# Two causal attentions with their 16 heads written out instead of looped over on the engines

## What was changed

The helper that gave an engine its five turns of three heads and the last head now calls the body 16 times, with the head's number as a constant of the program. SyncE's steps are written out likewise. The work of a head, its order on each engine, its buffers and its semaphores stay; every wait compares with a constant.

```diff
 def each_head(eng, body, turns, rest):
 
-    with eng.Fori(0, turns) as turn:
-        for r in range(3):
-            body(Head(turn, r), False)
-    for r in range(rest):
-        body(Head(turns, r), r == rest - 1)
+    for r in range(3 * turns + rest):
+        body(Head(0, r), r == 3 * turns + rest - 1)
...
             store_shift(Head(0, 0))
-            with sp.Fori(0, 4) as turn:
-                for r in range(3):
-                    step(Head(turn, r), True, False)
-            for r in range(4):
-                step(Head(4, r), 12 + r + 2 < H, 12 + r + 1 == H)
+            for r in range(H):
+                step(Head(0, r), r + 2 < H, r + 1 == H)
```

## The computation

```python
x = x + _L0_attn_a_ref(_layernorm(x), W_qkv, W_o)      # causal attention with rotary
x = x + _L0_ffn_ref(_layernorm(x), ...)
x = x + _L0_attn_b_ref(_layernorm(x), W_Q, W_K, W_V, W_O)   # causal attention
x = x + _L0_ffn_ref(_layernorm(x), ...)
...  # linear attention, gated ffn, attention over heads, gated ffn

# both causal attentions, H = 16, d_k = 16, S = 4096:
scores = jnp.einsum('bhqd,bhkd->bhqk', Q, K) / jnp.sqrt(jnp.float32(d_k))
scores = jnp.where(jnp.tril(jnp.ones((S, S), dtype=bool)), scores, -jnp.inf)
attn = jax.nn.softmax(scores, axis=-1)
out = jnp.einsum('bhqk,bhkd->bhqd', attn, V)
```

## Where the time went without the edit

| what | before |
|---|---|
| time, median of 3 runs | 6332.41 us (6327.78 to 6339.79) |
| time of the profiled execution | 6339.66 us |
| its span on the core | 6337.9 us |
| TensorE matmul busy | 5662.7 us (89%) |
| TensorE weight loads busy (overlap matmuls) | 3385.3 us (53%) |
| VectorE busy | 4182.0 us (66%) |
| ScalarE busy | 2696.5 us (43%) |
| GpSimd busy | 1260.9 us (20%) |
| instructions that the trace counts | 169186 |
| instruction queues q8 and q14 | 8.37 MB and 2.10 MB |

### One profiled run, no edit

One profiled execution on the slowest core, in us unless ns is written; L12 is line 12 of the kernel. 1 busy time (PEld: TensorE's weight loads), 2 busy tenths in 40 slices (PEclk: granted clock), 3 DMA queues, 4 the chain that ended last, 5 costly groups with the idle time before them and its releaser, 6 DMA issues. The chain is left out here.

```text
span 6337.9 us, 169186 instructions
## 1 busy us (share of the span) xinstructions
PE 5662.7 (89%) x63492; PEld 3385.3 (53%) x63492; DVE 4182.0 (66%) x6934; ACT 2696.5 (43%) x5424; POOL 1260.9 (20%) x681
## 2 busy tenths in 40 slices
PE   7599999999995986999999999969888989688789
PEld 3245555555553652555555555446554555466655
DVE  5688898888853236888898888332345622899822
ACT  1047776777771221676776777702221111000011
POOL 1497900000000111000000000001221000677700
PEclk9789999999997996899999999979999999777799
DMA  5412201001003133101001010031101110100010
GB/s 175 139 50 79 76 29 33 25 27 33 19 6 121 33 102 102 31 19 33 29 22 33 19 33 19 5 113 37 37 13 58 37 48 27 35 20 20 10 45 27
DMA packets 216611, 288.34 MB, mean 45 GB/s; under 512 B 17186, under 2 KB 188196, under 8 KB 207140
## 3 DMA queue, kind: packets, MB, share of 16 engines
q1 hardware_dynamic: 198180, 246.14, 12.5%
q0 software_dynamic: 4064, 25.18, 1.2%
q10 hardware_dynamic: 13600, 6.56, 0.4%
HBM read 183.19 MB, written 94.11 MB: 44 GB/s over the span
## 5 line engine op out<-in xcount | busy, mean ns | idle before, releaser
L357 DVE TENSOR_REDUCE a_piece_max<-a_first_ps 128x1 f32<-128x512 f32 (+3 forms) x4608 | 2643.4, 639 | 490.1 <-PE a_first_ps L240 457.4
L329 ACT ACTIVATE a_exps<-a_second_ps 128x512 f32<-128x512 f32 (+3 forms) x4608 | 2242.3, 566 | 1109.5 <-PE a_second_ps L240 1105.8
L240 PE MATMUL a_first_ps<-a_k_rows,a_q_rows 96*32 96x512 bf16 (+3 forms) x18432 | 2063.2, 379 | 140.4 <-DMA a_v_cols<-v_cols 99.0
L240 PE MATMUL a_second_ps<-a_q_rows,a_k_rows 98*32 98x512 bf16 (+3 forms) x18432 | 1893.9, 365 | 36.1 <-ACT a_exps L329 26.4
L276 PE MATMUL a_acc_ps<-a_exps,a_v_cols 128*32 128x512 f32 (+3 forms) x9216 | 1244.9, 561 | 1.5 <-issue 1.0
L240 PEld LDWEIGHTS a_first_ps<-a_k_rows,a_q_rows 96*32 96x32 bf16 x18432 | 683.0, 96 | 783.3 <-DVE a_piece_max L357 401.2
L240 PEld LDWEIGHTS a_second_ps<-a_q_rows,a_k_rows 98*32 98x32 bf16 x18432 | 735.0, 97 | 597.6 <-ACT a_exps L329 272.7
L894 POOL MEMSET m_spread<- 16x256 f32 x2 | 0.6, 302 | 2814.4 <-POOLq L1966 2814.4
L1040 PE MATMUL f_up_ps<-f_xt,f_wi 128*128 128x512 f32 x896 | 408.5, 599 | 6.6 <-DMA f_bias_out<-in_L_ffn_down_bias_dram 6.6
L276 PEld LDWEIGHTS a_acc_ps<-a_exps,a_v_cols 128*32 128x32 f32 x9216 | 357.5, 110 | 97.4 <-ACT a_exps L329 4.5
L1051 PE MATMUL f_y_ps<-f_wd,f_act_t 128*128 128x256 f32 x1792 | 392.1, 379 | 0.0
(11 more groups left out here) (216 smaller groups left out, 5471.8 us busy)
## 6 DMA issues: line engine op xcount, KB each, us to landing
v_cols<-p_v_tiles SPq DMA_DIRECT2D x16, 1024.0 KB, 6.9
a_v_cols<-v_cols SPq DMA_DIRECT2D x32, 512.0 KB
f_raw<-x SPq DMA_DIRECT2D x32, 512.0 KB, 4.6
q_parts<-p_parts SPq DMA_DIRECT2D x32, 384.0 KB, 2.7
k_parts<-p_parts SPq DMA_DIRECT2D x32, 384.0 KB, 2.7
a_q_rows<-q_parts SPq DMA_DIRECT2D x32, 384.0 KB
a_k_rows<-k_parts SPq DMA_DIRECT2D x32, 384.0 KB
x<-f_y SPq DMA_DIRECT2D x24, 512.0 KB, 3.2
```

The lines of the kernel that those rows point to most:

```text
L240: done = pe.matmul(out[c:c + 32], left[:, c:c + 32], right, start=start, stop=stop, tile_position=(0, c))
L329: nc.scalar.activation(exps[:, t % NE, start:BANK], second_ps[:, t % NS, start:BANK], ACT.Exp, scale=HD ** -0.5).then_inc(exp_ready, 1)
L357: nc.vector.reduce_max(piece_max[:, qt, piece:piece + 1], first_ps[:, j % FS, 0:width], AX.X).then_inc(first_read, 1)
```

## Expected

The prediction took TensorE to bound the kernel where the change acts. Eight jumps of 5.5 us (idle time, next slice's loss, lower clock) make 44 us: 6332 - 44 = 6288 us, range 6255 to 6312.

## On the chip

The kernel now needs 0.87% less time.

The kernel with all heads written out took 6280.40 us (6271.70 to 6288.95), against 6338.39 us for the kernel before: 0.9913 of it, with a 95% interval of 0.9903 to 0.9924. Both are medians of six runs; the 6332.41 us given for the kernel before is the median of its first three. The profiled execution took 6280.22 us, with a span of 6278.2 us against 6337.9 us.

What follows compares the result with a forecast made beforehand.

Steps and rivals of the forecast that it cites:

- heads with tighter tails: At the ends of heads: if their tails get tighter as well, some 15 us more gain than forecast; no chance of its own.
- waits with constants give nothing inside a turn: Inside a turn of three heads: instructions preparing waits already hide behind TensorE's matmuls, so constants should gain nothing there.
- five turns have four jumps: In each attention's loop: five turns have four jumps, so two attentions have eight, 44 us in all.
- all engines jump back at the stop: Between turns, at 960 us: TensorE stops 3.67 us without visible cause, just when all engines jump to their loop tops.
- longer straight code has no stops of its own: Across head boundaries: code is straight for three heads without such a stop, so longer straight code should run likewise.
- The rival, a stop at every change of heads: At 30 head boundaries instead of eight: 22 more stops of 5.5 us, 6453 us; slower had 0.06.
- The other rival: At the eight jumps: only idle time goes, clock and refill losses stay; gain 30 us, 6302 us; no own chance.
- a jump costs 5.5 us: Between turns: about 3.7 us idle, 0.45 us in the next slice and 1.4 us of clock, all on the path.
- the jump that the prediction read: First attention, at 960 us: TensorE falls to 4.33 of 8 us, and the next head's dip comes after 104 us.

## Afterwards

### Why the prediction was right, and by how much its terms were off

**The main cause.** TensorE stopped each time it jumped back over its long loop body of three heads. The branch took 3.4 to 3.9 us, work started again haltingly and at a lower clock, and a head with a jump took 101 to 104 us instead of 95.7. Eight such heads make 58.8 us of the 59.7 us between the spans. With TensorE alone put back into its loop, the kernel took 6334.67 us, 1.000 of the kernel before (0.999 to 1.001); with TensorE alone written out it took 6283.61 us, 0.9926 (0.9909 to 0.9942).

**The size: luck has a share.** The forecast was 44 us less, from 6332 to 6288; the kernel lost 58.0, from 6338.39 to 6280.40. The times lie closer than the gains because the kernel before measured 6 us more in six runs than in the three that the forecast started from. The gain is also what the prediction gave for heads with tighter tails, 15 us more than forecast, but that is not what happened: the dip at the end of a head is 7.63 of 8 us as before, and heads without a jump took 95.7 us as before. The shortfall lies in the price of a jump.

**That waits with constants give nothing inside a turn: right.** The trace of the kernel before has 18166 records more (169186 against 151020), mostly register instructions, and its heads without a jump took 95.7 us all the same, but for the first of each attention and one of 98.0. With one jump per attention and twelve heads still on register values the time was 6297.94 us; a cost that went with those heads would have made it 6326.

**That five turns have four jumps: right.** Of the ten branches of TensorE's loop, eight took 3.4 to 3.9 us and the two exits 83 ns.

**That all engines jump back at the stop: wrong for VectorE, without effect on the sum.** VectorE jumps about one head before TensorE (at 859.9 us where TensorE jumps at 961.6). It stopped there for 2.7 to 3.0 us, also with TensorE alone written out, and in that run the heads there took 95.7 us.

**That longer straight code has no stops of its own: right.** The rival, a stop at every change of heads and 6453 us, did not come: the heads of the kernel after follow each other at 95.7 to 95.8 us from the second on. The other rival, 6302 us if the lower clock and the refill stay, did not come either: at the change of heads that had the jump, the slice behind the dip is 7.96 us busy at a clock of 1.00. Nor did the loop save any loading of instructions. The larger instruction queue moved 511 packets while TensorE looped over three heads and 463 with its heads written out, whatever the other engines did.

**That a jump costs 5.5 us: too small, it cost 7.3 us** (58.8 / 8). The prediction read one jump, in the first attention, and put 4.1 us of idle time and 1.4 us of lower clock. The head with that jump took 102.7 us, 7.0 over 95.7. Two things were missed. The first is that there are two stops, not one. The weight loads show it, the matmuls of that jump hardly: these are the weight loads of the kernel before at the jump that the prediction read, with the idle time before them.

```profile
965.61 0.11 PEld L240 LDWEIGHTS a_first_ps<-a_k_rows,a_q_rows 96*32 96x32 bf16 x4 [3.96 <-issue]
968.95 0.12 PEld L240 LDWEIGHTS a_first_ps<-a_k_rows,a_q_rows 96*32 96x32 bf16 x4 [2.23 <-issue]
```

TensorE ran for a good microsecond after the jump and then loaded nothing for another 2.23 us. The matmuls have only 0.41 us of this as idle time; through most of it their rows show seven matmuls with V, whose ends are modelled:

```profile
966.57 1.87 PE L276 MATMUL a_acc_ps<-a_exps,a_v_cols 128*32 128x512 f32 x7
968.85 1.01 PE L276 MATMUL a_acc_ps<-a_exps,a_v_cols 128*32 128x512 f32 x1 [0.41 <-issue]
```

The second is that the jumps of the second attention are dearer, 7.9 us against 6.8. The difference is idle time: of the matmuls' idle time beyond that of a usual head, a jump has 5.2 us there and 4.0 in the first attention. At a jump of the second attention the second stop falls ahead of the matmuls with V and shows in the matmuls too:

```profile
3154.00 0.51 PE L240 MATMUL a_first_ps<-a_k_rows,a_q_rows 96*32 96x384 bf16 x4 [1.47 <-issue]
```

Over all eight jumps this idle time is 36.7 us, 4.6 a jump. The rest, 22.1 us or 2.8 a jump, lies in stretches that the profile counts as busy. The lower clock is part of it, as the slices around this jump show in the kernel before (busy times of the engines in the order TensorE matmuls, weight loads, VectorE, ScalarE, GpSimd, then the clock):

```profile
3136.00:3144.00 8.00, 7.82 (x154) 4.88 (x150) 4.57 (x9) 5.84 (x14) 0.00 (x0) 1.00 0.03 6
3144.00:3152.00 8.00, 4.02 (x110) 2.59 (x99) 0.29 (x1) 4.18 (x12) 0.00 (x0) 0.95 0.05 12
3152.00:3160.00 8.00, 6.53 (x94) 2.64 (x90) 3.92 (x8) 2.99 (x6) 0.00 (x0) 0.63 0.53 133
```

The clock was 0.63 in the slice behind that stop, so most of it ran at the lower level of 1.2 GHz, where the jump that the prediction read had 0.87. How the rest divides between the lower clock and the part of the second stop that counts as busy, these rows don't say; it is 2.8 us a jump in the first attention and 2.7 in the second.

**Why the jump is dear: it goes back over a long body.** A short loop put at the same eight places, jumping back over a single wait, left the time at 6281.82 us, 0.9915 of the kernel before (0.9898 to 0.9932). Elsewhere in the kernel TensorE jumps back over bodies of 50 to 702 records in 0.2 us, and over the 5971 of three heads in 3.4 to 3.9. Twice as long a body, six heads, jumped in 3.5 and 3.8 us, so the price did not go on rising with the length. That these stops are the loading of instructions is read from the trace, not isolated by a run: at the jump of 961.6 us a packet of 16384 bytes on the instruction queue began at 962.7 and took 1.34 us, the branch ended at 965.4, the next packet began at 966.35 and took 1.06 us, and the second stop ended at 968.9. All eight jumps of the kernel before show the same: the branch ended 1.3 to 1.4 us after the end of the packet that began during it, and the second stop 1.2 to 1.7 us after the end of the next one.

The Trainium skill, "Runtime: NRT & Kernel Launch", section "Instruction fetch mechanics", describes such a stop: each engine reads its program ahead in sequence, in blocks of 16 KiB, and a taken branch to code outside the current window of two blocks has to fetch the block first. The trace agrees with the fetch (0.2 us for the short bodies, 3.4 to 3.9 us and a packet for the long one) and, on the queue that follows TensorE's program, with the block: its packets are of 16384 bytes, where those of the other instruction queue are nearly all of 8192. The window of two blocks does not fit TensorE here: at 277 TensorE records per packet, as in the kernel after, the longest of the short bodies, 1366 records, is an estimated five blocks, and it jumped in 0.2 us. The same section gives TensorE 128 KiB for instructions and most other engines 32 KiB. That size would hold the five blocks and not the estimated 40 of three heads; no run here looked for the length at which a jump becomes dear.

### What to carry to other kernels

Look for a loop's own line in the trace: here a branch of some microseconds instead of 0.2 on TensorE told of a body too long to jump back over, and every turn paid for it, 7.3 us at the bounding engine. On ScalarE and VectorE look behind the branch, since its own row stays short. Then write the loop out or make fewer turns of it, on the bounding engine first; here that alone gave 0.9926, and straight code cost nothing in return that these runs show. Removing the register arithmetic of waits gave nothing by itself here, where TensorE is busy with the work between them.

### What the runs showed of the hardware

- The dear jump shows twice: as a branch of 3.4 to 3.9 us, and, in the weight loads, as a second stop of 1.1 to 2.3 us that ends about 3 us after the first. Three of the eight second stops are put down to VectorE by the profile and end as far behind a packet as the others. A slice of TensorE's matmuls shows the second one only in part.
- On ScalarE and VectorE the branch row itself is short (45 and 63 ns), and the stop comes behind it: with TensorE written out, ScalarE sat idle for 2.58 us after the first of its jumps and TensorE then waited 1.79 us for it. While TensorE made its own jump, this was hidden.
- A program that loops over a long body moved more instruction packets than the one written out: 511 against 463 on the larger queue. With turns of six heads there were 494. By an estimate, most of the excess goes with the register instructions and not with the jumps: TensorE has 8682 records more than with all heads written out when it loops over three heads and 6934 more with six, which at 277 records per packet is 31 of the 48 packets too many and 25 of the 31. That leaves two or three packets a jump.
